# Value products of the second attention: four heads at a time instead of two, with eight exponential buffers instead of four

## The chip, the cores and the metric

The kernel runs on one core of one Trainium2 chip. The time is device microseconds (us) of that core for one launch. Before the change the median of three runs is 2455.1 us (2451.92 to 2456.77).

## The reference, cut to what matters

Sixteen sequences of 512 tokens with 256 channels pass through two transformer layers. The first has a one-head attention and a feed-forward net with its operands rounded to a 4-bit grid. The second layer has the attention that the change touches, with 16 heads of 16 channels:

```python
q = q * cos + _rotate_half_interleaved(q) * sin
k = k * cos + _rotate_half_interleaved(k) * sin
attn = jnp.einsum('bhnd,bhmd->bhnm', q, k) * scale
attn = jax.nn.softmax(attn, axis=-1)
out = jnp.einsum('bhnm,bhmd->bhnd', attn, v)
```

Beside it stands a feed-forward net that mixes 256 leaves of a binary tree, whose probabilities are products of eight levels of sigmoids.

## The kernel before, in words

One sequence is one "batch" of the code. The program is written as periods, one for each batch, with a lead-in and a drain at the ends; each period has 64 positions. At each position every engine does, in an order written out by hand, its share of three things: a unit of the second attention's row maxima, a unit of its exponentials, and the "dense" steps that the table `DENSE` puts at that position (everything else: norms, first attention, both feed-forward nets, projections). The second attention of a batch is spread over two periods, counted by offsets from 0 to 127: the 64 maximum units are at offsets 16 to 79 (`OFF_MAX`), the 64 exponential units at offsets 42 to 105 (`OFF_EXP`). So in one period the late exponentials of one batch stand beside the first steps of the next.

Sixty-four units are 16 heads times four blocks of 128 keys. They come in four groups of 16 units, a group being four heads. `exp_unit_of` (L126) gives the order inside a group: the four heads of key block 0, then the four of key block 1, and so on.

What TensorE (PE) does at a position, in program order (L736 to L774): the maximum product (L697) of one unit, the exponential's score product (L705) of one unit, then, at every second position, `pv_pair`: the value products (L716) of the two units whose exponentials ScalarE (ACT) has just made; then transposes of finished groups (L725 for the maxima, L733 for the outputs), and the dense steps. At positions in `MAX_LAST` the maximum comes last. A score product is bf16 with 512 columns into one of two PSUM banks (`EX`); ACT takes its exponential (L880) into one of four buffers of `pe_buf`, in fp32. A value product has the 128 x 17 values of one head (16 channels and a column of ones that sums the row) as the stationary operand and the 128 x 512 exponentials as the moving one, in fp32. Its 17 output rows go to partitions 0, 32, 64 or 96 of one bank, `PV`, by the head's place in its group, so the four heads of a key block use four different strips of 32 columns of the array. In the trace each fp32 value product is two matrix instructions (two passes) and two weight loads.

Waits around the change: a pair waits for the second of its exponentials (`exp_done`); ACT, before it writes a buffer again, waits for the pair that read it (`pv_done`); at the end of a group ACT copies `PV` to `oT` (L885) and the next group's first pair waits for that copy. The SP queue waits on `pv_done` too: `stack` (L419 to L431) issues 24 DMAs that lay the three bf16 parts of the next batch's queries and keys over the old ones of the same group, in `QS` and `KS`. `stack_max` (L433 to L436) issues the one DMA that puts a group's maxima (as extra rows of `QS`) where the exponentials' score products read them. Both kinds stand in one queue: at position 2 the 24 DMAs of the next batch's group 0, at position 7 the maxima of this batch's group 2, whose first exponential (unit 32) is at position 10.

Other names that the prediction uses: `hT` (L643) are the transposes of the rounded hidden row block, which wait for GpSimd's (POOL's) last step L1207; `xn1T` (L581) are the transposes after the second norm (VectorE, DVE, L960); `leaf` (DVE, L1073) is the tree; `part0`, `part1` split queries and keys into bf16 parts.

Of the kernel before, what the change touches and what calls it, by code (L numbers as in the profile page):

```python
# [25 lines left out]
T = SEQ // P  # L26
# [5 lines left out]
H, D = 16, 16  # L32
# [5 lines left out]
MAGIC = 1.5 * 2.0 ** 22  # L38
BELOW1 = 1.0 - 2.0 ** -24
LEVELS = (range(0, DEPTH - 2), (DEPTH - 2,), (DEPTH - 1,))  # L40
NE = 4
UNITS = H * T

Q_PART = (0, 0, 1, 1, 0, 2)
# [50 lines left out]
OFF_EXP = 42  # L95
# [30 lines left out]
def exp_unit_of(u):  # L126

    g, k = divmod(u, HG * T)
    return g * HG + k % HG, k // HG
# [7 lines left out]
def wait_for(eng, sem, b, per_batch, k):  # L137

    v = b * per_batch + k
    if not isinstance(v, int) or v > 0:  # L140
        eng.wait_ge(sem, v)


def wait_apart(eng, passed, *waits):


    for sem, b, per_batch, k in waits:
        v = b * per_batch + k
        if not isinstance(v, int) or v > 0:
            eng.wait_ge(sem, v)  # L150
            eng.sem_inc(passed, 1)


def program(nc, x_in, w_qkv0, w_gate, w_up, w_down, wq1, wk1, wv1, wqf, routers, leaf_values, wout, wout_b,
            cos_in, sin_in, sign_in, out):
    ctx = ExitStack()
    with ctx:
        def sb(name, shape, dt=F32):
            return ctx.enter_context(nc.sbuf_tensor(name, shape, dt))

        def sem(name):
            return ctx.enter_context(nc.semaphore(name))
# [33 lines left out]
        V1 = sb("V1", [P, 2, T, H, D + 1])  # L196
        pe_buf = sb("pe_buf", [P, NE, SEQ])
        oT = sb("oT", [P, SEQ])
# [57 lines left out]
        exp_filled, exp_done, pv_done = sem("exp_filled"), sem("exp_done"), sem("pv_done")  # L256
# [96 lines left out]
        def steps(chain, p, par, pos, dense, lead):  # L353

            if dense:
                for step, i in chain.get(pos, ()):
                    yield p + 1, (par + 1) % 2, step, i
            if lead:
                for step, i in chain.get(pos - POSITIONS, ()):
                    yield p + 2, par, step, i  # L360
# [26 lines left out]
        def _(sp):  # L387
# [31 lines left out]
            def stack(b, g):  # L419

                if g == 0:
                    sp.wait_ge(ones_set, 1)
                wait_apart(sp, passed[0], (part2, b, 2, 2),
                           (stacked, b, 16 * STACKS * NG, 16 * STACKS * g),
                           (pv_done, b - 1, UNITS // 2, 8 * (g + 1)))
                for tens, which, q in ((QS, Q_PART, 0), (KS, K_PART, 1)):
                    for blk, part in enumerate(which):
                        for e in range(2):
                            r = blk * D + e * (D // 2)
                            sp.dma_start(tens[r:r + D // 2, HG * g:HG * g + HG, :],  # L430
                                         parts[32 * g:32 * g + 32, part, q, e, :]).then_inc(stacked, 16)  # L431
# [33 lines left out]
        def _(pe):  # L465
# [226 lines left out]
            def max_unit(b, u):  # L692
                h, t = divmod(u, T)
                if u % 16 == 0:
                    wait_for(pe, stacked, b, 16 * STACKS * NG, 16 * STACKS * (u // 16 + 1))
                wait_for(pe, max_read, b, UNITS, u - 1)
                nc.tensor.matmul(MX[u % 2][:, :], QS[0:KDATA, h, t * P:(t + 1) * P], KS[0:KDATA, h, :],  # L697
                                 start=True, stop=True).then_inc(max_filled, 1)

            def exp_unit(b, u):  # L700
                h, m = exp_unit_of(u)
                if u % 16 == 0:
                    wait_for(pe, nm_stacked, b, 16 * NG, 16 * (u // 16 + 1))
                wait_for(pe, exp_done, b, UNITS, u - 1)
                nc.tensor.matmul(EX[u % 2][:, :], KS[0:KALL, h, m * P:(m + 1) * P], QS[0:KALL, h, :],  # L705
                                 start=True, stop=True).then_inc(exp_filled, 1)

            def pv_pair(b, u, par):

                wait_for(pe, exp_done, b, UNITS, u + 2)  # L710
                if u % 16 == 0:
                    wait_for(pe, o_copied, b, NG, u // 16)
                for v in (u, u + 1):
                    h, m = exp_unit_of(v)
                    q = 32 * (h % HG)
                    last = nc.tensor.matmul(PV[q:q + D + 1, :], V1[:, par, m, h, :], pe_buf[:, v % NE, :],  # L716
                                            start=(m == 0), stop=(m == T - 1))
                last.then_inc(pv_done, 1)

            def turn_max(b, g, units_b, units):  # L720
                wait_for(pe, nm_split, b, 4 * NG, 4 * (g + 1))
                wait_for(pe, max_read, units_b, UNITS, units)
                dst = MX[turn_bank(OFF_NM[g])][:, :].bitcast(BF16)
                for t in range(T):
                    last = nc.tensor.transpose(dst[0:3 * HG, t * P:(t + 1) * P],  # L725
                                               nm[:, g % 2, t, :, :].rearrange("p i h -> p (i h)"), ident_bf[:, :])
                last.then_inc(nm_turned, 1)

            def turn_out(b, g, units_b, units):
                wait_for(pe, o_copied, b, NG, g + 1)  # L730
                wait_for(pe, max_read, units_b, UNITS, units)
                for t in range(T):
                    last = nc.tensor.transpose(MX[turn_bank(OFF_FIN[g])][:, t * P:(t + 1) * P], oT[:, t * P:(t + 1) * P], ident[:, :])  # L733
                last.then_inc(o_turned, 1)

            def period(p, lo, hi, has_dense, lead, par):  # L736
                for pos in range(POSITIONS):
                    here = [(p - back, pos + back * POSITIONS, (par + back) % 2) for back in range(lo, hi + 1)]

                    def maxima():  # L740
                        for b, off, _ in here:
                            for g in range(NG):
                                if off - 1 == OFF_NM[g]:
                                    wait_for(pe, nm_copied, b, NG, g + 1)
                                if off - 1 == OFF_FIN[g]:
                                    wait_for(pe, o_read, b, NG, g + 1)
                        for b, off, _ in here:
                            if 0 <= off - OFF_MAX < UNITS:
                                max_unit(b, off - OFF_MAX)


                    late = pos in MAX_LAST or any(off - 1 in OFF_NM + OFF_FIN for b, off, _ in here)
                    if not late:
                        maxima()
                    for b, off, _ in here:
                        if 0 <= off - OFF_EXP < UNITS:
                            exp_unit(b, off - OFF_EXP)
                    for b, off, v_par in here:
                        u = off - OFF_EXP - 2
                        if 0 <= u < UNITS and u % 2 == 0:  # L760
                            pv_pair(b, u, v_par)
                    if late:
                        maxima()

                    issued = pos - OFF_MAX
                    ub, un = (p, issued) if issued > 0 and lo == 0 else (p - 1, min(issued + POSITIONS, UNITS))
                    for b, off, _ in here:
                        for g in range(NG):
                            if off == OFF_NM[g]:
                                turn_max(b, g, ub, un)  # L770
                            if off == OFF_FIN[g]:
                                turn_out(b, g, ub, un)
                    for b, _, step, i in steps(chain, p, par, pos, has_dense, lead):
                        dense(b, step, i)  # L774

            walk(pe, period)


        @block.scalar
        def _(act):  # L780
# [95 lines left out]

            def exp_unit(b, u):
                wait_for(act, exp_filled, b, UNITS, u + 1)
                wait_for(act, pv_done, b, UNITS // 2, (u - NE) // 2 + 1)
                nc.scalar.activation(pe_buf[:, u % NE, :], EX[u % 2][:, :], ACT.Exp, scale=D ** -0.5).then_inc(exp_done, 1)  # L880

            def copy_out(b, g):
                wait_for(act, pv_done, b, UNITS // 2, 8 * (g + 1))
                wait_for(act, o_turned, b, NG, g)
                nc.scalar.activation(oT[:, :], PV[:, :], ACT.Copy).then_inc(o_copied, 1)  # L885

# [468 lines left out]
```

## Time and profile before

| | |
|---|---|
| median of the three runs | 2455.1 us |
| profiled execution: span from first to last instruction | 2448.5 us |
| runs' median less that span | 6.6 us |
| PE busy | 2216.3 us, 91% |
| DVE busy | 1742.8 us, 71% |
| ACT busy | 1086.5 us, 44% |
| POOL busy | 1044.4 us, 43% |
| value products (L716), 2048 matrix instructions | 546.4 us busy on PE |

The page gives the span of the profiled execution and no separate time of its own, so the 6.6 us between span and median stand for what lies around the instructions. Busy time of PE counts overlapping matrix instructions once; the ends of its instructions are modelled, so distances from start to start are the safer measure. "Granted clock" is the share of TensorE's full speed that the chip allowed.

### The profile page before, as it was taken

How to read it: one execution, taken by the hardware profiler on the slowest of the kernel's cores; microseconds unless marked ns; L12 is line 12 of the kernel's file. 1: busy time of each engine (PE TensorE's matmuls, PEld its weight loads, DVE VectorE, ACT ScalarE, POOL GpSimd, SP SyncE). 2: the span in 40 equal slices, each digit the busy share in tenths (PEclk: the TensorE clock that was granted, in tenths of full speed). 3: DMA queues.
4: the chain of work that ended last, by engine and by line, in shares of the span. 5: the costliest groups of instructions: out<-in, count | busy, mean ns of one | idle time of the engine just before them, and what ended most of it. 6: DMA issues, size and time to landing. Idle time of an engine off the chain costs nothing.

```text
span 2448.5 us, 39294 instructions
## 1 busy us (share of the span) xinstructions
PE 2216.3 (91%) x11286; PEld 1280.7 (52%) x11286; DVE 1742.8 (71%) x3191; ACT 1086.5 (44%) x2108; POOL 1044.4 (43%) x1057
## 2 busy tenths in 40 slices
PE   4768999998989999998999989898998989999787
PEld 3656464554546455464645546464554646455311
DVE  8567767767776776877777677777768777776552
ACT  2222444444444444544445444544544444454444
POOL 3555534354443434444344454434345443434300
PEclk7979999999999999999999999999999999999899
DMA  3001000010010001001010100101001000100010
GB/s 98 1 19 37 27 29 31 27 45 23 21 38 30 33 28 36 29 22 38 29 36 27 36 26 25 35 30 38 28 25 35 26 33 29 40 27 25 27 46 10
DMA packets 84618, 76.04 MB, mean 31 GB/s; under 512 B 13489, under 2 KB 83888, under 8 KB 84400
## 3 DMA queue, kind: packets, MB, share of 16 engines
q1 hardware_dynamic: 84400, 73.39, 9.1%
q8 instruction: 106, 1.74, 0.3%
q14 instruction: 112, 0.92, 0.1%
HBM read 13.83 MB, written 8.39 MB: 9 GB/s over the span
## 4 chain that ended last, share of the span: by engine, by line
PE 67%; DVE 15%; issue 9%; ACT 4%; SPq 2%; POOL 2%; DMA 1%; DVEq 0%; ACTq 0%; POOLq 0%
PE pv L716 16%; PE dense L298 9%; PE dense L300 8%; PE dense L299 8%; PE max L697 8%; PE exp L705 6%; PE dense L650 3%; PE dense L655 3%; DVE negm L1150 3%; ACT pe_buf L880 2%; SPq L430 2%; DVE th L1073 2%; DVE xn L960 2%; PE dense L643 2%; PE dense L581 1%
## 5 line engine op out<-in xcount | busy, mean ns | idle before, releaser
L880 ACT ACTIVATE pe_buf<-exp 128x512 f32<-128x512 f32 x1024 | 601.8, 597 | 692.4 <-PE exp L705 690.5
L1150 DVE TENSOR_REDUCE negm<-max 128x1 f32<-128x512 f32 x1024 | 686.8, 684 | 306.8 <-PE max L697 295.6
L716 PE MATMUL pv<-pe_buf,V 128*17 128x512 f32 x2048 | 546.4, 613 | 26.7 <-ACT pe_buf L880 22.4
L697 PE MATMUL max<-KS,QS 96*128 96x512 bf16 x1024 | 380.6, 391 | 89.4 <-DVE negm L1150 85.3
L705 PE MATMUL exp<-QS,KS 99*128 99x512 bf16 x1024 | 398.5, 392 | 12.5 <-DMA QS<-nmT 12.5
L697 PEld LDWEIGHTS max<-KS,QS 96*128 96x128 bf16 x1024 | 94.1, 98 | 392.6 <-DVE negm L1150 176.1
L1203 POOL TENSOR_TENSOR hv<-hv,hc 128x704 f32<-128x704 f32 (+1 forms) x80 | 145.8, 1823 | 203.0 <-DVE hc L935 203.0
L298 PE MATMUL dense<-Wgu,qT 128*128 128x352 f32 x512 | 198.7, 388 | 1.8 <-DVE hv L1026 1.8
L1199 POOL TENSOR_TENSOR hv<-hv,rcp 128x704 f32<-128x704 f32 x64 | 88.9, 1389 | 238.5 <-DVE rcp L929 238.5
L716 PEld LDWEIGHTS pv<-pe_buf,V 128*17 128x17 f32 x2048 | 61.4, 96 | 227.0 <-ACT pe_buf L880 127.1
L705 PEld LDWEIGHTS exp<-QS,KS 99*128 99x128 bf16 x1024 | 100.7, 99 | 145.2 <-ACT pe_buf L880 65.6
L299 PE MATMUL dense<-Wgu,qT 128*128 128x352 f32 x512 | 165.2, 323 | 0.0
L300 PE MATMUL dense<-Wgu,qT 128*128 128x352 f32 x512 | 164.9, 322 | 0.0
L1205 POOL TENSOR_TENSOR hv<-hv,hc 128x704 f32<-128x704 f32 (+1 forms) x80 | 146.5, 1831 | 6.3
L1303 POOL TENSOR_TENSOR y<-y,fo 128x256 f32<-128x256 f32 x64 | 46.6, 729 | 230.7 <-DVE fo L1159 230.7
L1207 POOL TENSOR_TENSOR hv<-hv,scl 128x704 f32<-128x704 f32 (+1 forms) x80 | 119.8, 1498 | 6.3
L298 PEld LDWEIGHTS dense<-Wgu,qT 128*128 128x128 f32 x512 | 97.1, 190 | 35.3 <-issue 23.8
L835 ACT ACTIVATE th<-dense 128x352 f32<-128x352 f32 x128 | 59.4, 464 | 122.1 <-PE dense L300 122.1
L960 DVE TENSOR_SCALAR xn<-x,mv,rstd 128x256 f32<-128x256 f32 x128 | 102.7, 832 | 8.4 <-POOL rstd L1217 8.3
L650 PE MATMUL dense<-Wd,hT 128*128 128x256 f32 x384 | 99.1, 396 | 0.9 <-ACT hT L804 0.9
L1250 POOL TENSOR_TENSOR y<-x,bias 128x1024 f32<-128x1024 f32 x16 | 37.9, 2369 | 143.1 <-DMA out<-y 142.8
L299 PEld LDWEIGHTS dense<-Wgu,qT 128*128 128x128 f32 x512 | 96.9, 189 | 3.7
(219 smaller groups left out, 4490.4 us busy)
## 6 DMA issues: line engine op xcount, KB each, us to landing
QS<-parts SPq DMA_DIRECT2D x768, 32.0 KB
KS<-parts SPq DMA_DIRECT2D x768, 32.0 KB
x<-in_L_attn_x SPq DMA_DIRECT2D x16, 512.0 KB, 4.2
out<-y SPq DMA_DIRECT2D x16, 512.0 KB, 3.0
QS<-nmT SPq DMA_DIRECT2D x64, 12.0 KB
y<-in_L_attn_W_qkv SPq DMA_DIRECT2D x1, 768.0 KB, 7.9
pq<-in_L_ffn_w_down SPq DMA_DIRECT2D x1, 704.0 KB, 8.9
parts<-in_L_ffn_w_gate SPq DMA_DIRECT2D x1, 640.0 KB, 5.4
```

What stands on the lines that cost most here:

```text
L298: nc.tensor.matmul(out_, lhs[1], rhs[0], start=first, stop=False)
L299: nc.tensor.matmul(out_, lhs[0], rhs[1], start=False, stop=False)
L300: return nc.tensor.matmul(out_, lhs[0], rhs[0], start=False, stop=last)
L650: nc.tensor.matmul(o[:, 0:C], hT[:, j, :], Wd[:, j, :], start=(j == 0), stop=False)
L697: nc.tensor.matmul(MX[u % 2][:, :], QS[0:KDATA, h, t * P:(t + 1) * P], KS[0:KDATA, h, :], start=True, stop=True).then_inc(max_filled, 1)
L705: nc.tensor.matmul(EX[u % 2][:, :], KS[0:KALL, h, m * P:(m + 1) * P], QS[0:KALL, h, :], start=True, stop=True).then_inc(exp_filled, 1)
L716: last = nc.tensor.matmul(PV[q:q + D + 1, :], V1[:, par, m, h, :], pe_buf[:, v % NE, :], start=(m == 0), stop=(m == T - 1))
L880: nc.scalar.activation(pe_buf[:, u % NE, :], EX[u % 2][:, :], ACT.Exp, scale=D ** -0.5).then_inc(exp_done, 1)
L960: nc.vector.tensor_scalar(xn[:, t, :], x[:, t, :], mv[:, L, t, 0:1], rstd[:, L, t:t + 1], ALU.subtract, ALU.mult).then_inc(ln_done[L], 1)
L1150: nc.vector.tensor_reduce(negm[:, g % 2, t, h % HG:h % HG + 1], MX[u % 2][:, :], AX.X, ALU.max, negate=True)\
L1203: nc.gpsimd.tensor_tensor(v, v, c, ALU.add).then_inc(s["add"], 1)
L1205: nc.gpsimd.tensor_tensor(v, v, c, ALU.subtract).then_inc(s["sub"], 1)
```

## The change

`pv_pair` becomes `pv_quad`: at every fourth position it issues the four value products of one key block, in a row, and counts one completion. `exp_done` is waited for at u + 4, so for the fourth exponential. A quad for units u to u + 3 stands at offset u + 46, a pair for u and u + 1 stood at u + 44; so of the even positions that had a pair, those with remainder 2 by 4 keep their products (now four), and the others (44, 48, 52, ...) lose theirs. `pe_buf` has eight buffers, and all waits on `pv_done` count quads.

```diff
-NE = 4
+NE = 8
+QUADS = (H * T) // 4
@@ stack
-                           (pv_done, b - 1, UNITS // 2, 8 * (g + 1)))
+                           (pv_done, b - 1, QUADS, 4 * (g + 1)))
@@ tensor
-            def pv_pair(b, u, par):
-
-                wait_for(pe, exp_done, b, UNITS, u + 2)
+            def pv_quad(b, u, par):
+
+                wait_for(pe, exp_done, b, UNITS, u + 4)
                 if u % 16 == 0:
                     wait_for(pe, o_copied, b, NG, u // 16)
-                for v in (u, u + 1):
+                for v in range(u, u + 4):
                     h, m = exp_unit_of(v)
                     q = 32 * (h % HG)
                     last = nc.tensor.matmul(PV[q:q + D + 1, :], V1[:, par, m, h, :], pe_buf[:, v % NE, :],
@@ period of tensor
-                        u = off - OFF_EXP - 2
-                        if 0 <= u < UNITS and u % 2 == 0:
-                            pv_pair(b, u, v_par)
+                        u = off - OFF_EXP - 4
+                        if 0 <= u < UNITS and u % 4 == 0:
+                            pv_quad(b, u, v_par)
@@ scalar
-                wait_for(act, pv_done, b, UNITS // 2, (u - NE) // 2 + 1)
+                wait_for(act, pv_done, b, QUADS, (u - NE) // 4 + 1)
@@ copy_out
-                wait_for(act, pv_done, b, UNITS // 2, 8 * (g + 1))
+                wait_for(act, pv_done, b, QUADS, 4 * (g + 1))
```

## Rows read from the trace of the kernel before

**Rows 1.** The page: span, busy time, share of the span, instructions.

```profile
span 2448.5 us, 39294 instructions
PE 2216.3 (91%) x11286; PEld 1280.7 (52%) x11286; DVE 1742.8 (71%) x3191; ACT 1086.5 (44%) x2108; POOL 1044.4 (43%) x1057
```

**Rows 2.** The page: chain of waits that ended last, share of the span by engine.

```profile
PE 67%; DVE 15%; issue 9%; ACT 4%; SPq 2%; POOL 2%; DMA 1%; DVEq 0%; ACTq 0%; POOLq 0%
```

**Rows 3.** Busy time in three stretches of one period, all instructions; columns in first line.

```profile
core 0: us, PE busy (x) PEld busy (x) DVE busy (x) ACT busy (x) POOL busy (x), PEclk, DMA share, GB/s
1029.60:1121.90 92.30, 91.17 (x494) 54.61 (x495) 62.21 (x126) 42.17 (x82) 33.41 (x40) 1.00 0.10 33
1121.90:1151.90 30.00, 24.09 (x111) 12.46 (x104) 29.13 (x48) 14.14 (x28) 20.57 (x18) 0.89 0.07 20
1151.90:1174.90 23.00, 20.44 (x104) 11.37 (x102) 15.37 (x26) 10.52 (x21) 9.52 (x9) 1.00 0.12 37
```

**Rows 4.** The same stretches, the value products of L716 alone.

```profile
1029.60:1121.90 92.30, 23.15 (x90) 2.74 (x92) 1.00 0.10 33
...
1151.90:1174.90 23.00, 4.36 (x18) 0.48 (x16) 1.00 0.12 37
```

**Rows 5.** Timeline of PE around one pair: start, length (us), line, tiles, count.

```profile
1077.13 0.39 PE L705 MATMUL exp<-QS,KS 99*128 99x512 bf16 x1
1077.45 1.04 PE L716 MATMUL pv<-pe_buf,V 128*17 128x512 f32 x4
1078.42 0.60 PE L697 MATMUL max<-KS,QS 96*128 96x512 bf16 x2
1078.86 0.38 PE L705 MATMUL exp<-QS,KS 99*128 99x512 bf16 x1
```

**Rows 6.** Timeline of PE, a pair of heads 2 and 3 with L725 behind it.

```profile
1121.62 0.61 PE L716 MATMUL pv<-pe_buf,V 128*17 128x512 f32 x2
1121.63 0.39 PE L725 MATMUL max<-ident_bf,nm 128*12 128x128 bf16 x4
1122.06 0.60 PE L716 MATMUL pv<-pe_buf,V 128*17 128x512 f32 x2
```

**Rows 7.** Timeline of the SP queue from position 2 on.

```profile
1152.39 8.72 SPq L430 DMA_DIRECT2D QS<-parts  x12
1161.16 8.97 SPq L430 DMA_DIRECT2D KS<-parts  x12
1170.48 0.76 SPq L436 DMA_DIRECT2D QS<-nmT  x1
```

**Rows 8.** Timeline of PE: the exponential's product that needs those maxima.

```profile
1174.87 0.38 PE L705 MATMUL exp<-QS,KS 99*128 99x512 bf16 x1
```

**Rows 9.** Chain of waits in the drain: maxima's DMA, then its reader at once.

```profile
2317.41 2.19 DMA QS<-nmT
2319.64 0.61 PE exp L705
```

**Rows 10.** Timeline of POOL: the last step ahead of one hT.

```profile
1097.18 1.39 POOL L1207 TENSOR_TENSOR hv<-hv,scl 128x704 f32<-128x704 f32 x1
```

**Rows 11.** Timeline of PE: that hT.

```profile
1099.58 0.88 PE L643 MATMUL dense<-ident,hv 128*128 128x128 f32 x6
```

**Rows 12.** Timeline of all engines: the last norm step, then xn1T; a pair's wait.

```profile
1108.50 1.04 PE L716 MATMUL pv<-pe_buf,V 128*17 128x512 f32 x4 [0.25 <-ACT pe_buf L880]
1108.91 0.41 DVE L960 TENSOR_SCALAR xn<-x,mv,rstd 128x256 f32<-128x256 f32 x1 [0.16 <-POOL rstd L1217]
...
1109.69 1.04 PE L581 MATMUL dense<-ident,xn 128*128 128x128 f32 x8
```

**Rows 13.** Timeline of the last exponentials, with no dense work left.

```profile
2430.81 1.04 PE L716 MATMUL pv<-pe_buf,V 128*17 128x512 f32 x4 [0.47 <-ACT pe_buf L880]
...
2432.21 1.08 ACT L880 ACTIVATE pe_buf<-exp 128x512 f32<-128x512 f32 x2 [0.96 <-PE exp L705]
...
2432.86 1.04 PE L716 MATMUL pv<-pe_buf,V 128*17 128x512 f32 x4 [0.47 <-ACT pe_buf L880]
```

## The prediction, made before the changed kernel was built

> **What bounds the kernel now.** I read the page's busy times first: PE is busy for 91% of the span, DVE for 71%, and nothing else for half of it [rows 1]. The reader should take this as a hint and not as a proof, since a share over the whole span mixes stages. The chain of waits says the same more firmly: 67% of it is PE, but 15% is DVE and 9% is time without a visible wait [rows 2]. So I cut one period, from one reading of a group's maxima by PE (unit 32's exponential, position 10) to the next, into three stretches [rows 3]. Stretch A, 92.3 us, from position 10 to the second gate product at position 53: PE is busy for 91.2 of it and DVE for 62.2, so PE sets its length. Stretch B, 30.0 us, the tree and the rotation of the keys: DVE is busy for 29.1, PE for 24.1 of which a part at a granted clock below full, so DVE sets it. Stretch C, 23.0 us, ends when the maxima have arrived through the SP queue: the 24 stacking DMAs start at 1152.39, the maxima's DMA is queued behind them and goes out at 1170.48 [rows 7], and unit 32's product starts at 1174.87 [rows 8], 4.39 us later. In the drain, where this product does wait, it follows that DMA's start by 2.23 us [rows 9]. So PE came 2.2 us after the data here; over the 13 such groups of the full periods (two rows each, alike) the margin is 0.0 to 4.2 us, mean 1.5. C belongs to SP's queue with a small margin.
>
> **What a pair costs, and a quad.** The pair at 1077.45 is followed by the next product at 1078.42, so it holds PE for 0.97 us. Before it, PE goes from the exponential's product to the pair in 0.32 us, where a bf16 product of the same size otherwise gives way after 0.22 (two maxima from 1078.42 to 1078.86) [rows 5]. So a pair costs 0.97 + 0.10 = 1.07 us. Its four matrix instructions start two and two: two at 1121.62 and two at 1122.06 [rows 6], 0.44 apart. What runs together? Program order is head 2 pass one, head 2 pass two, head 3 pass one, head 3 pass two, then the four transposes of L725, which use the first strip of columns. Yet those transposes start at 1121.63, ahead of the second two passes [rows 6]. So PE starts work for a free strip past work that waits for its own strip, three strips were busy at once, and the second two passes kept their 0.44 us. I take it that a pair runs as both heads' first passes, then both heads' second ones, and that two more strips do as well: a quad holds PE for 0.98 us (0.01 more for two more starts) and 0.10 ahead of it, 1.08. Two pairs cost 2.14, so each quad frees 1.06 us. The trace has no case with four strips, so the price is bounded: 1.06 us if four run together; 0.19 us if only two do (three steps of 0.44 and a last one of 0.97 - 0.44 = 0.53, 1.85; with 0.10 before it 1.95, against 2.14). I take 1.06, since the row with three strips is the nearest.
>
> The Trainium skill's page "TensorE: Matmul & The Clock Gate" (Part 3: Packing small matmuls — row/col tiling) says that matrix instructions start and end in program order and that only weight loads are pulled ahead. By it the two that start together would be the two passes of one head, and four heads would run one after the other. The trace disagrees: L725 is later in the program and started 0.43 us earlier than the second two passes [rows 6]. The same section's table gives 2.38 times for three column tiles, not three times; at that efficiency (0.79) an estimate for four tiles of two 0.44 us passes each is 4 x 0.88 / (4 x 0.79) = 1.11 us instead of 0.98, and the forecast below would be some 20 us later.
>
> **Stretch A.** It holds 90 matrix instructions, 22.5 pairs [rows 4]; 11 quads (positions 10, 14, ... 50) replace 22 pairs: 11 x 1.06 = 11.7 us. Some of it meets waits that the removed pairs covered.
> - hT, four times a period. The last one has its data at 1097.18 + 1.39 = 1098.57 [rows 10] and starts at 1099.58 [rows 11]: 1.0 us to spare. Between its hidden block's last product (position 33) and it (position 42) the pairs at 36 and 40 go, 2.1 us: 1.1 exposed. The same two rows for the other three leave 4.2, 1.6 and 2.0 us against 2.1: 0.6 together.
> - xn1T: the norm ends at 1109.32, the transposes start at 1109.69 [rows 12]; the pair at position 48 (1108.50) goes: 1.06 - 0.37 = 0.7 exposed.
> - Group 3's maxima (the rows of [rows 7, 8] one group later): their reader stands 2.84 us behind the DMA's start, so 0.6 to spare; the pair at position 24 goes: 0.4.
> - L725 at position 38 ran inside a pair on a free strip; with all four taken it comes behind: 4 x 0.06 = 0.25.
> - DVE now does 62.2 us of work in some 84 instead of 92.3 (74% instead of 67%). The cost of this is unknown, 0 to 3 us a period; I take 1.1, near the low end since in 92 us PE is idle for only 1.1 now.
>
> A shrinks by 11.7 - 4.15 = 7.5 us.
>
> **Stretches B and C.** B keeps its length: DVE's work does not change and it covers what PE saves. In C, 18 instructions [rows 4], 4.5 pairs, become two quads at positions 2 and 6: 2.1 us freed, but PE can gain no more than its margin to the maxima. Over the 13 groups the smaller of margin and 2.1 has mean 1.2. SP's queue with its 24 DMAs is what is late next. The waits of SP on value products stay at the same positions: the last quad of a group is at the position of its last pair (10, 26, 42).
>
> **Waits of the change itself.** A quad waits for its fourth exponential, whose score product was issued one position earlier, as for a pair's second; behind it in PE's queue stand that position's maximum at times and its dense steps. The wait in A is 0.25 us at 1108.50 [rows 12], where a pair goes away; I cost it at nothing. ACT's wait for a buffer: unit u needs the quad issued four positions before, as before within two; nothing.
>
> **Head and drain.** In the first period with exponentials, two quads stand where PE bounds: 2 us. In the drain there is no dense work: a pair every 2.05 us (2430.81 to 2432.86), and PE waits 0.47 us of it for ACT [rows 13]. ACT starts 1.40 us after a pair does, on the first score product behind it, and two exponentials take 1.08 [rows 13], one some 0.6 (the group's mean). A quad cycle there: 1.40 to ACT's start on unit u + 5, 0.60 for it, then a score product into the bank it freed, 1.40 - 0.97 = 0.43 to ACT's start on unit u + 7 and 0.60 for that: 3.1 us with the handovers, against 4.1. Sixteen quads of the drain lie outside SP's stacking stretches: 16 us; about a quarter goes back to the maxima's DMA, whose 2.2 us stays: 12.
>
> **Sum.** 14 periods x (7.5 + 1.2) = 122, with 2 and 12: 136 us. 2448.5 - 136 = 2312; with the 6.6 us by which the runs' median exceeds the span, 2319.
>
> **Rivals.**
> 1. *All freed time reaches the end.* The covers above are refilled because work ahead of the waits comes earlier too, and C takes its whole 2.1: 14 x 13.8 + 2 + 16 = 211 us, 2244. For it: DVE is idle for 30 us of A. Against: hT's last margin of 1.0. Chance 0.12.
> 2. *Three strips at a time.* The fourth head starts at the second step: 0.44 us longer, 0.62 freed. A 6.8 less 2 of waits, C 1.1: 14 x 5.9 + 8 = 91, 2364. For it: three is the most the trace shows. Chance 0.07.
> 3. *The quad is two pairs in a row,* because only two strips stream or because of program order: 0.19 us freed. A 2.1, C 0.4, drain 2: 37 us, 2418. So the change would not do what it says. Against it: rows 6. Chance 0.12.
> 4. *Slower, by the clock.* In B, where PE pauses, the granted clock is 0.89 on average, in A 1.00 [rows 3]. With pauses of up to 1 us at hT and xn1T, PE might fall to the lower of its two levels, 1.2 GHz, in A as well. Ten us of A at that level do 5 us less work; from 17 us per period on the gain of 8.7 is gone, and at 30 us the time is 2455 + 14 x 6.3 - 14 = 2529. Against it: B's lower clock came where PE was busy for 24.1 of 30 us; A would keep some 79 of 85. Chance 0.05.
>
> **How the numbers follow.** The forecast has 0.64; its own range, with DVE's unknown (0 to 3 us a period, 42 us in all) and the drain, is 2290 to 2350. The range of 2250 to 2405 reaches over rival 2 and to the edges of rivals 1 and 3, and leaves out rival 4, most of rival 3 and some of rival 1. A measurement of this kernel can tell 0.2% (5 us) from no change. Faster: the forecast, rivals 1 and 2 and most of rival 3, 0.92; within 0.2%: a rest of rival 3 whose small gain is eaten, 0.03; slower 0.05.
>
> **What would show it.** Right: quads of eight matrix instructions whose starts are four and four, 0.44 apart, the next product 0.98 after the first; stretch A near 85 us with new idle time of PE ahead of hT and xn1T; B still 30; unit 32's product about 2.2 us behind the DMA in nearly all periods. Wrong: eight starts two by two over 1.3 us (rival 3); a granted clock below 1.00 in A (rival 4); DVE nearly full in A.

## The result, and the profile after

The changed kernel takes 2354.5 us (median of four runs, 2350.9 to 2356.5) against 2453.8 for the kernel before (median of four runs, one more than the three of the section on the time before): a ratio of 0.959 with a 95% interval of 0.958 to 0.961, about 99 us less. The forecast was 2319, with a range of 2250 to 2405 and a chance of 0.92 for faster. So the direction and the range held, and the gain came out at 99.5 us of the profiled executions (2448.5 to 2349.0) where 136 had been forecast.

The page of the changed kernel, in the order of [rows 1, 2], with its group of value products (busy time, mean ns of one, idle before). The program is one line longer than before, so L716 has become L717, and so on.

```profile
span 2349.0 us, 39278 instructions
PE 1989.4 (85%) x11286; PEld 1266.7 (54%) x11286; DVE 1743.3 (74%) x3191; ACT 1084.3 (46%) x2108; POOL 1045.2 (44%) x1057
...
PE 51%; DVE 19%; issue 10%; SPq 9%; POOL 6%; ACT 3%; DMA 2%; DVEq 0%; ACTq 0%; POOLq 0%
...
L717 PE MATMUL pv<-pe_buf,V 128*17 128x512 f32 x2048 | 288.4, 637 | 8.9 <-ACT pe_buf L881 8.8
```

The count of matrix instructions is the same and PE's busy time fell by 227 us, while the span fell by 99. Less than half of what PE was spared reached the end. The chain says where to look: PE's share of it fell from 67% to 51%, and SP's queue went from 2% to 9%, POOL from 2% to 6%, DVE from 15% to 19%.

The three stretches of the same period as in [rows 3], all instructions, then the value products alone as in [rows 4] (length; busy time of PE, PEld, DVE, ACT, POOL with counts; PEclk, DMA share, GB/s).

```profile
995.20:1080.60 85.40, 81.06 (x491) 53.84 (x495) 60.68 (x125) 42.02 (x82) 32.42 (x39) 1.00 0.11 35
1080.60:1111.00 30.40, 21.74 (x117) 12.76 (x110) 29.37 (x48) 14.01 (x28) 22.90 (x20) 0.89 0.07 20
1111.00:1131.50 20.50, 17.62 (x99) 10.80 (x96) 14.76 (x25) 10.73 (x21) 9.06 (x6) 1.00 0.12 41
```

```profile
995.20:1080.60 85.40, 11.99 (x92) 1.59 (x96) 1.00 0.11 35
```

One period can mislead, so I cut all 14 full periods of each trace at the same events. A runs from unit 32's product to the tree's start, B from there to the first stacking DMA, C from there to the next unit 32's product. The means, in us; the margin is the distance from the start of the maxima's DMA to the unit 32's product that reads them; the drain runs from the product that ends the 14th period to the end of the program:

| kernel | A | B | C | period | margin | drain |
|---|---|---|---|---|---|---|
| before | 92.55 | 29.74 | 21.23 | 143.52 | 3.68 | 128.9 |
| changed | 85.51 | 30.91 | 20.30 | 136.71 | 2.57 | 125.6 |
| difference | -7.04 | +1.17 | -0.93 | -6.81 | | -3.3 |
| forecast | -7.5 | 0 | -1.2 | -8.7 | | -12 |

Fourteen periods make 95.3 us, the drain 3.3, and the lead-in 0.9 (the first such product starts at 309.4 instead of 310.3): together the 99.5. The forecast is missed by some 36 us: 16 in B, 9 in the drain, 6 in A, 4 in C and 1 in the lead-in. B, the stretch that was to keep its length, got longer: all of its 1.17 us are in the tree, from its first step to the end of its last (11.09 us before, 12.26 after, means of the 14 periods). The drain gave a quarter of what was asked of it. These two were worth testing.

### The profile page after: what moved, and what is told of

Read it like the earlier page. It is cut to its first block, busy times and chain, and to the rows that moved or that the text cites. A ratio compares the mean times of both kernels' runs of the same rounds, so it can differ in the third digit from the quotient of the medians.

```text
span 2349.0 us, 39278 instructions
## 1 busy us (share of the span) xinstructions
PE 1989.4 (85%) x11286; PEld 1266.7 (54%) x11286; DVE 1743.3 (74%) x3191; ACT 1084.3 (46%) x2108; POOL 1045.2 (44%) x1057
## 4 chain that ended last, share of the span: by engine, by line
PE 51%; DVE 19%; issue 10%; SPq 9%; POOL 6%; ACT 3%; DMA 2%; DVEq 0%; ACTq 0%; POOLq 0%
SPq L431 9%; PE dense L299 8%; PE dense L300 7%; PE dense L301 7%; PE pv L717 7%; PE max L698 6%; PE exp L706 5%; DVE negm L1151 5%; PE dense L651 4%; PE dense L656 3%; DVE th L1074 2%; DVE hv L1074 2%; PE dense L644 1%; DMA QS<-nmT 1%; PE max L734 1%
## 5 line engine op out<-in xcount | busy, mean ns | idle before, releaser
L698 PE MATMUL max<-KS,QS 96*128 96x512 bf16 x1024 | 387.8, 395 | 179.6 <-DVE negm L1151 138.9
L717 PE MATMUL pv<-pe_buf,V 128*17 128x512 f32 x2048 | 288.4, 637 | 8.9 <-ACT pe_buf L881 8.8
L961 DVE TENSOR_SCALAR xn<-x,mv,rstd 128x256 f32<-128x256 f32 x128 | 97.7, 793 | 13.0 <-POOL rstd L1218 10.8
L805 ACT ACTIVATE hT<-dense 128x512 f32<-128x512 f32 (+1 forms) x160 | 73.1, 512 | 59.0 <-PE dense L644 36.0
```

## Experiments

Each kernel was timed beside the kernel before on the same chip, where that one took 2450.0, 2450.7 or 2451.6 us, so the ratios are the safer comparison.

**1. Do four strips run at once?** A quad of two heads by two key blocks has the same count and uses only two strips.

```diff
-    return g * HG + k % HG, k // HG
+    pair, r = divmod(k, 2 * T)
+    return g * HG + 2 * pair + r % 2, r // 2
```

> The changed kernel with another order of the units in a group: a quad is two heads by two key blocks, so its four products use two strips of columns instead of four. Everything else (quads, positions, eight buffers, waits) stays. Theory (the gain is the concurrency of four strips): a quad holds PE for 1.85 us instead of 0.98 and its eight matrix instructions start two by two; stretch A grows from 85.5 to about 92, the time to some 2425 us (2405 to 2450). Rival (the gain came from half as many stops and switches between score and value products, and from the deeper buffers): the time stays within 10 us of 2354.

It took 2496.0 us, ratio 1.019 (1.017 to 1.020): slower than the pairs, and beyond both the theory's range and the rival's time. First the timeline of PE around one quad of the changed kernel, then its value products in two ways: those that start by 1029.2, and all of the quad, with first and last start.

```profile
1028.94 1.05 PE L717 MATMUL pv<-pe_buf,V 128*17 128x512 f32 x8
1029.93 0.43 PE L299 MATMUL dense<-Wgu,qT 128*128 128x352 f32 x1
...
L717 PE MATMUL pv<-pe_buf,V x4: 604/604/604, 1028.9 to 1029.0; 128*17 128x512 f32 x4
...
L717 PE MATMUL pv<-pe_buf,V x8: 592/598/604, 1028.9 to 1029.4; 128*17 128x512 f32 x8
```

The two-strip quad on its timeline (that kernel is one line longer still, so the value products are L718):

```profile
1063.29 1.90 PE L718 MATMUL pv<-pe_buf,V 128*17 128x512 f32 x8
1065.12 0.39 PE L707 MATMUL exp<-QS,KS 99*128 99x512 bf16 x1
```

With four strips the next product starts 0.99 us after the quad, with two 1.83. Over all 256 quads of the changed kernel the eight starts come four and four, the second four 0.44 us after the first where the granted clock is full and 0.83 in the 23 quads where it is half. On two strips they come two by two, at 0, 0.44, 0.87 and 1.30 us: as many start together as there are strips. So the price of a quad was forecast right, 0.98 us, and rival 3 is excluded. This settles what the prediction set against the Trainium skill's page "TensorE: Matmul & The Clock Gate" (Part 3: Packing small matmuls — row/col tiling): the passes of four heads interleave against program order, and the estimate of 1.11 us from the table there is not what this kernel shows (0.985 in the trace).

The experiment also tells what the new waits of A hang on. PE's waits in A, in us, times, longest: the changed kernel's five largest, then four of the two-strip kernel.

```profile
PE max L698 <- DVE negm L1151: 1.1, 2, 0.9
PE dense L582 <- DVE xn L961: 1.0, 1, 1.0
PE max L698 <- DVE fo L1160: 0.6, 1, 0.6
PE exp L706 <- DMA QS<-nmT: 0.6, 1, 0.6
PE max L698 <- ACT nmT L892: 0.5, 1, 0.5
```

```profile
PE max L699 <- DVE negm L1152: 0.9, 1, 0.9
PE dense L583 <- DVE xn L962: 0.8, 1, 0.8
PE max L699 <- DVE fo L1161: 0.6, 1, 0.6
PE max L699 <- ACT nmT L893: 0.5, 1, 0.5
```

The two-strip kernel has nearly the same waits although its PE is busy for 90.2 of the 94.3 us of its A, close to the 91.2 of 92.3 before [rows 3]. So they don't come from a DVE that is fuller (it is busy for 61.6 of the 94.3 us) or a PE that has less to do. What is left as their reason is that positions where a pair used to stand now have none; this is argued from the two lists and not tested by itself. It is also the likely reason why this kernel loses outright: its quads save 0.2 us each, and the gaps cost more (A takes 94.3 us on average). Its drain of 141.1 us, 12 longer than before, is not taken apart here.

**2 and 3. The eight buffers.** Quads with `NE = 4`; and pairs with `NE = 8`.

```diff
-NE = 8
+NE = 4
```

> The changed kernel with four exponential buffers again: quads alone. The exponential behind a quad must then wait until the quad has been read. Theory (buffers are a side matter; ACT is busy for half of a period only): stretch A within 0.5 us of 85.5, some 4 us more in the drain, 2355 to 2375 us. Rival (without the second half of the buffers the quads stall ACT, and PE behind it): each of the 256 quads costs 0.3 us or more, 2430 us and above.

> The kernel before with eight exponential buffers: buffers alone, with pairs. Theory: ACT hardly ever waits for a buffer in the trace of before, so nothing changes, 2454 us within 5. Rival (the buffers decouple ACT from PE and bring part of the gain): 2435 us or less.

Quads on four buffers took 2358.9 us, ratio 0.963 (0.961 to 0.965), A 85.75 instead of 85.51; pairs on eight took 2449.8, ratio 1.000 (0.999 to 1.001). The buffers do nothing for pairs and 0.2 to 0.4% for quads (by medians and by ratios); the gain is the quads'.

**4. Why did B get longer? The order of the store.** First one period of the kernel before, that of [rows 3]: the fourth stacking's first DMAs on the SP queue, POOL's bias step and the tree's first two steps on DVE, each from its own timeline (start, length, line, tiles, count; in brackets idle time and its releaser).

```profile
1099.76 8.50 SPq L430 DMA_DIRECT2D QS<-parts  x12
1120.99 2.37 POOL L1250 TENSOR_TENSOR y<-x,bias 128x1024 f32<-128x1024 f32 x1 [10.63 <-DMA out<-y]
1122.12 1.34 DVE L1071 TENSOR_SCALAR th<-hc 128x4 f32<-128x4 f32 x2
```

The bias step and the tree's first two steps in a typical period of the changed kernel:

```profile
944.17 2.38 POOL L1251 TENSOR_TENSOR y<-x,bias 128x1024 f32<-128x1024 f32 x1 [10.36 <-DMA out<-y]
944.34 2.32 DVE L1072 TENSOR_SCALAR th<-hc 128x4 f32<-128x4 f32 x2
```

And in the changed kernel's period that corresponds to [rows 3]: the SP queue, then POOL, then DVE.

```profile
1060.08 8.50 SPq L431 DMA_DIRECT2D QS<-parts  x12
1068.62 8.46 SPq L431 DMA_DIRECT2D KS<-parts  x12
1077.43 0.41 SPq L459 DMA_DIRECT2D out<-y  x1
```

```profile
1082.06 2.40 POOL L1251 TENSOR_TENSOR y<-x,bias 128x1024 f32<-128x1024 f32 x1 [11.89 <-DMA out<-y]
1084.43 1.33 POOL L370 TENSOR_TENSOR ebuf<-pq,cos 128x512 f32<-128x512 f32 x1
```

```profile
1080.95 0.25 DVE L1074 SCALAR_TENSOR_TENSOR hv<-hc,th 128x8 f32<-128x8 f32 x2
...
1082.25 3.66 DVE L1074 SCALAR_TENSOR_TENSOR hv<-hc,th 128x128 f32<-128x128 f32 x2
```

In this last period the tree's two 128x8 steps run at 1080.95, with POOL idle, and take 0.25 us. At 1082.06 POOL's bias step begins and the rotation follows it at once; from then on two 128x128 steps take 3.66 us. POOL had sat idle for 11.89 us until the output's store had landed, and that store stands in the SP queue behind the 24 stacking DMAs, which take 17.3 us (1060.08 to 1077.43). Those start at position 44, late in A, and their time is fixed. The change took 1.8 us off the time from the stacking's start to the tree's (22.4 to 20.6 us, the same in nearly all periods). So the bias step, which before began 1.6 us ahead of the tree on average (1.1 in the period shown), now begins 0.2 us behind its start, and almost the whole of it stands in the tree: two 128x4 steps take 2.32 us beside it instead of 1.34. Over the 14 periods POOL's busy time within the tree rose from 8.5 to 10.0 us. In the period at 1080 the bias step came so late that five of the tree's eight levels were done; there the tree took 11.4 us, no longer than before (11.5), so that period shows how the steps collide and not the growth. The theory was then that the store, moved ahead of the stacking, gives B back.

```diff
-OFF_STORE = 109
+OFF_STORE = 107
```

> The changed kernel with the output's store ahead of the fourth stacking block in SP's queue (position 43 instead of 45). In the changed kernel the bias step of POOL waits for that store, which stands behind 24 DMAs of 17.4 us; since stretch A became shorter the bias step now runs into the first steps of the tree on DVE, and DVE steps beside a POOL step take the length of the POOL step. Theory: the bias step ends more than 10 us ahead of the tree, stretch B goes from 31.0 to 28.9 us, and the time falls by 14 x 2.1 = 29 us to 2325 (2318 to 2335). Rival (B grew because PE comes out of its pauses at the lower clock later): B stays at 31, 2354 us within 5.

It took 2305.4 us, ratio 0.941 (0.940 to 0.943): 49 us better than the changed kernel by the medians, 44 by the ratios, where 29 had been expected; B 27.38 instead of 30.91. SP, POOL and DVE in that kernel:

```profile
1045.51 0.41 SPq L459 DMA_DIRECT2D out<-y  x1
1046.27 8.53 SPq L431 DMA_DIRECT2D QS<-parts  x12
1054.84 8.46 SPq L431 DMA_DIRECT2D KS<-parts  x12
```

```profile
1052.08 2.37 POOL L1251 TENSOR_TENSOR y<-x,bias 128x1024 f32<-128x1024 f32 x1
1065.07 1.58 POOL L370 TENSOR_TENSOR ebuf<-pq,cos 128x512 f32<-128x512 f32 x1 [10.62 <-DMA KS<-parts]
```

```profile
1064.20 0.50 DVE L1074 SCALAR_TENSOR_TENSOR hv<-hc,th 128x128 f32<-128x128 f32 x2
1064.73 0.76 DVE L1074 SCALAR_TENSOR_TENSOR th<-hc,hv 128x256 f32<-128x256 f32 x2
1065.53 3.37 DVE L1074 SCALAR_TENSOR_TENSOR hv<-hc,th 128x512 f32<-128x512 f32 x2
```

The same two 128x128 steps take 0.50 us with POOL idle, against 3.66 beside the bias (2.40) and a rotation step (1.33): each of the two waited for about one POOL step. The Trainium skill's page "SBUF — State Buffer" (Summary: rules for kernel authors) has a rule of this kind: of a VectorE instruction with two inputs in SBUF and a GpSimd instruction that reads SBUF, the one that issues second is blocked until the first has finished. The trace agrees: 3.66 is close to 2.40 + 1.33, and 0.50 is what the two cost alone.

The stacking, now behind the store, ends later against the tree, and POOL's rotation waits for it (the releaser in brackets). That looks like a second cause, but the rotation starts no later than it did: 2.56 us behind the tree's start on average, against 2.58 in the changed kernel, where it stood behind the bias step. What differs is that no POOL step runs beside the tree before the rotation, so that by then 12 to 14 of the tree's 16 steps are done, where the changed kernel has done 3 on average.

**7. The same with pairs.** The kernel before with the store ahead.

> The kernel before (pairs, four buffers) with the output's store at position 43 as in the run with quads, which took stretch B to 27.2 us and the time from 2354 to 2305. Theory (the bias step of POOL ran beside the tree of DVE in the kernel before too, by some 1.2 us less): B falls from 29.8 to about 27.2, the time by 14 x 2.4 = 34 us to 2416 (2408 to 2425), less some part where the margin in C takes it up. Rival (only with quads does POOL's bias step meet the tree): 2450 us within 6.

It took 2444.5 us, ratio 0.997 (0.996 to 0.998), 6 us instead of the expected 34, with B 0.7 us shorter. The theory that the bias step alone does the harm fell here. POOL and DVE of that kernel:

```profile
1104.82 2.35 POOL L1250 TENSOR_TENSOR y<-x,bias 128x1024 f32<-128x1024 f32 x1
1117.42 1.30 POOL L369 TENSOR_TENSOR ebuf<-pq,cos 128x512 f32<-128x512 f32 x1 [10.24 <-DMA KS<-parts]
```

```profile
1116.64 0.23 DVE L1071 TENSOR_SCALAR th<-hc 128x4 f32<-128x4 f32 x2
...
1117.48 2.53 DVE L1073 SCALAR_TENSOR_TENSOR hv<-hc,th 128x32 f32<-128x32 f32 x2
```

The bias is 12 us ahead of the tree, and still the tree stalls, from the moment at which the rotation starts. With pairs A is longer, so the rotation, which waits for the stacking, starts 0.8 us after the tree's start, when some 5 of its 16 steps are done, and not 2.4 us after it as in the lines of experiment 4. New theory: any POOL step beside the tree costs. The text recorded for the next run goes further and puts experiment 4's gain down to a rotation held back; the two distances of 2.56 and 2.58 us above speak against that part.

**9 and 10. Hold the rotation back.** In pairs and in quads POOL waits for the tree's seventh level before it rotates; the store stays where it was.

```diff
                 elif step == "rope_q":
+                    wait_for(pool, leaf, b, 2 * DEPTH - 1, 13)
                     rope_even(pool, nc.gpsimd, b, 0, rope_q)
```

> The kernel before (pairs) with one added wait: POOL's rotation of the queries (six steps of 1.3 us) starts only when DVE has done the tree's first seven levels. Theory (a DVE step beside a POOL step takes about as long as the POOL step: two steps of 128 x 4 took 1.34 us in the tree of before and 0.23 in a period where POOL was idle; so what lengthens B is how much of the tree POOL's steps meet, and the earlier store helped the quads by holding back the rotation, not by moving the bias step): stretch B falls from 29.7 to some 27.5 us, the time by 14 x 2.2 = 31 us to 2420 (2410 to 2432). Rival (POOL's chain itself is late then, and the parts of the queries come later): B stays or grows, 2450 us or more.

> The changed kernel with the same wait, the store where it was. Theory: the bias step still meets the tree's first steps (some 2 us), the rotation does not: B falls from 30.9 to about 28, the time by 14 x 2.9 = 41 us to 2313 (2303 to 2328). Rival (what the earlier store brought came from the bias step): B falls by less than 1 us, 2340 us or more.

Pairs: 2433.5 us, ratio 0.993 (0.991 to 0.995), B 27.68 (2.1 shorter). Quads: 2325.1, ratio 0.948 (0.945 to 0.951), B 28.82 (also 2.1 shorter), 29 us better than the changed kernel by the medians. In both B shrinks by the same amount with one added wait, so the rotation beside the tree is shown to be a cost of its own, in the kernel before too. In both the gain was less than I expected (18 of 31 us with pairs, 29 of 41 with quads): C took 0.9 and 0.8 of the 2.1 back, with the maxima's margin up to 4.66 and 3.30. With quads the bias step still stands in the tree and costs two 128x64 steps 2.54 us instead of 0.36.

**11. Both, with the wait one level later.** Quads, store ahead, and the rotation behind the whole tree (15 in place of 13).

> The changed kernel with the earlier store and the rotation only after the whole tree. Theory: the tree's last level, 3.37 us beside POOL, falls to 1.3: 1.5 us per period, 2285 us (2275 to 2300). Rival (the rotation of the queries becomes the last of the chain to the parts, or meets DVE's rotation of the keys instead): 2305 us or more.

It took 2302.9 us, ratio 0.940 (0.937 to 0.943), B 27.42: no different from experiment 4. So with the bias step out of the way, holding the rotation back gives nothing more. The last level is free of the collision:

```profile
1061.44 1.29 DVE L1074 SCALAR_TENSOR_TENSOR hv<-hc,th 128x512 f32<-128x512 f32 x2
```

That is against 3.37 us in experiment 4. The collision has moved into DVE's own part of the rotation, which takes 7.0 us in the changed kernel, 9.1 in experiment 4 and 10.6 here, while the tree takes 12.3, 6.4 and 4.2 (means of the 14 periods). The rival, that POOL's steps meet DVE's rotation of the keys instead, was right here. 2303 and 2305 us, each beside a different run of the kernel before, can't be told apart; they are the best kernels of this study, 2% below the changed one.

**5. Is C held by SP's queue?** Group 0's stacking goes behind the maxima's DMA.

```diff
-OFF_STACK = (2, 10, 29, 44)
+OFF_STACK = (7, 10, 29, 44)
```

> The changed kernel with the first stacking block of the next batch at position 7 instead of 2 in SP's queue, behind the maxima's DMA of group 2 (position 6), not ahead of it. Theory (stretch C ends with that DMA, which waits behind 24 others for 17.4 us): unit 32's product no longer waits, C falls from 20.4 us to what PE and DVE need, about 18, and the time by 14 x 2.4 = 33 us to some 2321 (2310 to 2335). Rival (the stacking block, some 9 us later, then holds up the first maximum product at position 16, or C is bound by PE and DVE anyway): 2354 us within 6, or slower.

It took 2344.6 us, ratio 0.957 (0.955 to 0.958, against 0.958 to 0.961): a gain of 10 us by the medians and 6 by the ratios, where I expected 33. The margin went from 2.57 to 9.25 us, so SP's queue no longer mattered for C, and still B and C together went only from 51.2 to 50.0. The 14 periods gained 17 us by that, and the drain lost 14 (139.8 us for 125.6): there the first maximum product waits for the stacking that now starts later, which is what the rival had named. PE's largest single wait in that drain (us, times, longest):

```profile
PE max L698 <- DMA KS<-parts: 10.1, 1, 10.1
```

In the changed kernel itself the product comes 2.2 to 2.3 us behind the DMA's start in ten of the 14 periods, so there the queue did end C. In the period that corresponds to [rows 3] it did not; on SP's and on PE's timeline:

```profile
1128.23 0.76 SPq L437 DMA_DIRECT2D QS<-nmT  x1
```

```profile
1131.49 0.38 PE L706 MATMUL exp<-QS,KS 99*128 99x512 bf16 x1
```

The product comes 3.3 us behind the DMA's start here, more than the 2.23 of a reader that waits [rows 9]. Something else was at most 1.2 us behind the queue; what it is, is not settled.

**6. The drain.** Over the drain the granted clock was 0.96 before and 0.83 after. Here it is first before, then after, whole; then PE's wait for the maxima in that window, before and after (us, times, longest). The longest of each, 8.0 and 10.8 us, ends with the product at which the drain begins, so it lies ahead of the drain; inside it are 4.5 and 11.0 us.

```profile
2319.60:2448.50 128.90, 102.60 (x409) 22.58 (x409) 49.40 (x83) 60.02 (x108) 9.28 (x27) 0.96 0.08 28
```

```profile
2223.40:2349.00 125.60, 93.42 (x413) 22.29 (x413) 48.82 (x83) 59.97 (x108) 9.23 (x27) 0.83 0.09 28
```

```profile
PE exp L705 <- DMA QS<-nmT: 12.5, 5, 8.0
```

```profile
PE exp L706 <- DMA QS<-nmT: 21.8, 5, 10.8
```

To test the clock, PE runs idle products into a free bank ahead of some exponentials of the drain; their results are not used.

```diff
+                            if not has_dense and (off - OFF_EXP) % 16 == 0:
+                                filler(30 if lo == 0 and pos == 10 else 8)
```

> The changed kernel with idle products (128 x 512, results unused) on PE in the drain only, in the places where PE waits for a group's maxima: 30 ahead of the first such wait, 8 ahead of each other one. They add work and are no part of the computation. Theory (the drain gave back 3 us instead of 12 because PE's granted clock fell to about 0.8 there, where it was 0.95 before): the clock rises above 0.9 and the time falls by 5 us (2 to 9). Rival (the drain is bound by SP's 24 DMAs per group and by their own chain): 2354 us within 2, or slower by the filler.

It took 2347.4 us, ratio 0.958 (0.956 to 0.959). The mean clock rose and the drain went from 125.6 to 122.3 us:

```profile
2224.20:2346.50 122.30, 92.97 (x453) 28.14 (x453) 48.59 (x83) 59.96 (x108) 9.23 (x27) 0.94 0.09 29
```

By the whole time the gain is 7 us by the medians and 4 by the ratios, whose intervals overlap with the changed kernel's; so one trace of each kernel puts the clock's part of the drain at about 3 us, and the times don't contradict it.

**8. Store, stacking and filler together.**

> All three edits on the changed kernel: store earlier, first stacking block behind the maxima's DMA, filler in the drain. Theory: their gains add up, 2305 - 30 - 5 = 2270 (2260 to 2290). Rival (with B and C shorter, the next limit in the same place, DVE or the stacking block, takes the gain): 2300 us or more.

It took 2307.2 us, ratio 0.942 (0.940 to 0.943): nothing beyond experiment 4. B and C come to 47.4 together, against 47.8 there, and the drain to 136.2, against 127.8: the later stacking costs in the drain what it gains in the periods, and the filler does not make up for it.

## Why the prediction was right, and by how much not

**The quad's price** was right: 0.98 us forecast, 0.985 measured, four strips at once. A's value products fell from 23.15 [rows 4] to 11.99 us, 11.2 us of busy time; the 11.7 of the forecast count from start to start.

**Stretch A** was right in its sum (7.0 of 7.5 us) and only partly in its items. PE's idle time in A rose from 1.13 to 4.34 us, 3.2, where 4.15 had been charged. The waits at xn1T (1.0 against 0.7) and for group 3's maxima (0.6 against 0.4) came as priced. The four at hT, priced at 1.7, did not come. The transposes of hT in A of the changed kernel (count, ns, first and last start), with no idle time listed before them:

```profile
L644 PE MATMUL dense<-ident,hv x24: 270/272/328, 1026.8 to 1060.5; 128*128 128x128 f32 x24
```

POOL's last step now ends 1.55 us ahead of the tightest hT of [rows 10, 11], where there had been 1.0: the work that starts POOL's chain comes earlier as well. That is what rival 1 said of all the covers, and it holds for this one. In hT's place stand short waits for DVE's and ACT's steps of the maxima, 2.2 us in the list of experiment 1. I had put 1.1 us down to a fuller DVE; experiment 1 shows nearly the same waits (2.0 us) with DVE no fuller than before, so the size was low and the reason wrong. A position left without its pair, and so without cover, is the reason that remains.

**Stretch B** is where the prediction failed: "B keeps its length: DVE's work does not change and it covers what PE saves." DVE's work did not change (3191 instructions on both pages), and B still grew by 1.17 us a period, 16 us in all, every bit of it in the tree. What I left out is that a short DVE step lasts as long as the POOL step beside it, and that POOL's steps are released by a queue that starts inside A. A shorter A slides the tree onto the bias step. The 29.1 of 30.0 us in [rows 3] that I read as DVE's work hold such waits already: in the kernel before two 128x4 steps took 1.34 us, against 0.23 in experiment 7. Experiments 4, 9 and 10 take parts of that collision away and shorten B to between 27.4 and 28.8.

**Stretch C** was right in mechanism at first (SP's queue with its 24 DMAs was next, and the margin fell from 3.68 to 2.57, toward the 2.2 that the DMA needs, which it reaches in ten of 14 periods) and near in size (0.9 for 1.2). That the queue alone holds C is not so: experiment 5 gained 1.2 us a period and met something else.

**The drain** failed in size: 3.3 us for 12. The quad cycle was right. Value products at the end of the drain, on PE's timeline:

```profile
2335.00 1.05 PE L717 MATMUL pv<-pe_buf,V 128*17 128x512 f32 x8 [0.20 <-ACT pe_buf L881]
...
2338.14 1.05 PE L717 MATMUL pv<-pe_buf,V 128*17 128x512 f32 x8 [0.20 <-ACT pe_buf L881]
```

That is 3.14 us for a forecast of 3.1. But "about a quarter goes back to the maxima's DMA", 4 us, was too little: inside the drain the wait for that DMA grew from 4.5 to 11.0 us, 6.5, since the stacking that precedes it has its fixed 17 us and PE merely arrives sooner. And the clock, which I had feared in A (rival 4), fell here instead: quads of the drain's slow parts hold PE for 1.84 us (one at 2330.78, the next product at 2332.62), against 0.98 at full clock. 16 less 6.5 less the 3.3 of experiment 6 is 6.2, where 3.3 were measured, so some 3 us of the drain stay open. PE's waits for DVE's L1160 there, 2.3 us, which the kernel before did not have, may be part of them.

**The rivals.** Rival 2's time, 2364, lies closer to the result than the forecast does, and its mechanism is refuted: starts are four and four. A time that fits is no evidence for a mechanism. Rival 4 did not come in A, where the granted clock stayed 1.00. Rival 3's two strips are what experiment 1 built, and they are worse than I priced them (2496 for 2418), since I gave them no gaps at empty positions; how much of the difference those gaps make is not measured.

## What to carry to other kernels

When an engine is relieved, ask not only which wait is next on it, but which work of the others keeps its place in time (a DMA queue with a fixed length, a store, a transfer's latency) while everything else slides: new neighbours can make an unchanged engine slower. A stretch "bound by DVE" has no fixed length if POOL works beside it. Where work is packed into fewer, larger pieces, the positions that it leaves empty lose their cover whatever the total.

## What the runs showed of the hardware that was not expected

- Four strips stream at once, in fp32 with two passes: a quad holds PE for 0.985 us, a pair for 0.97. As many matrix instructions start together as there are strips (four in the quad, two in the pair and in the two-strip quad), so the first passes of all four heads run ahead of the second pass of the first head.
- Short DVE steps beside POOL steps cost POOL's time and not their own: two 128x128 steps 3.66 us beside a 2.40 us and a 1.33 us step, 0.50 alone. So a DVE busy time holds waits for POOL.
- With fewer value products PE lost granted clock in the drain: from a mean of 0.96 to 0.83 (more of the time at 1.2 GHz, less at 2.4). Idle products brought the mean to 0.94.
